# Expert matmuls one iteration nearer, one small load and other weight scaling in a chunked delta-rule kernel with gated experts

### Which function is being tuned?

```python
def step(W, inp):
    xt, vt = inp
    y = xt @ W.T
    err = y - vt
    gW = scale * (err.T @ xt)          # scale = 2 / (8 * 256)
    return (W - eta * gW, y)
...
xn = _layernorm(x, axis=-1)
v = xn @ Wkv[d:].T + bkv[d:]
s = scan(step, W0, (xn, v))            # over 1024 steps
...
logits = xn @ router_w.T + router_b    # 16 experts
gate = top 6 of softmax(logits), divided by their sum (+ 1e-10)
out = out + x @ expert_w[e] * gate[:, e:e + 1]   # for e in range(16), x is xn
out = out / acc[:, None] + 1e-10 * sum of top_p
...
x = x + s * _silu(out)
```

### What does the change do?

The experts run four chunks behind instead of five and their gating five instead of six; the loop begins at iteration 4, and the last four chunks' experts write to four banks that other steps no longer need. State and bias come in one load, issued ahead of the third part of x. The experts' scale comes from each expert's largest magnitude instead of its sum of squares; GpSimd makes the scaled weights, ScalarE their high part, both ahead of the loop. In the iteration that forms a group's gates, the chunk is gated after `third_factor` and `top_logits`. The order of the operations ahead of the loop and behind it is new.

```diff
-EXPERT_LAG, GATE_LAG = 5, 6
+
+EXPERT_LAG, GATE_LAG = 4, 5
...
-FIRST_ITER = 3
+FIRST_ITER = 4
...
+FIRST_PIECES = (0, 2, 4, 6, 9, 12, PIECES + AHEAD)
...
+
+        experts_bank = [e_bank[j % E_BANKS][:] for j in range(CHUNKS - 4)]
+        for bank in (t_bank[:].rearrange("p h c -> p (h c)"), gram_bank[:], power_bank[:], factor_bank[:]):
+            experts_bank.append(bank.rearrange("p (e c) -> p e c", e=EXPERTS))
...
@@ -305,9 +311,9 @@
         def _(sp):
             for n, (a, b) in enumerate(x_parts):
                 sp.dma_start(x_all[:, a:b, :], x_in[:, a:b, :]).then_inc(x_loaded[n], 16)
+                if n == 1:
+                    sp.dma_start(small[:], small_in).then_inc(small_loaded, 16)
                 if n == 2:
-                    sp.dma_start(bias_eta[:], bias_in.broadcast_to([P, VR + 1])).then_inc(small_loaded, 16)
-                    sp.dma_start(state_raw[:], state_in).then_inc(small_loaded, 16)
                     sp.dma_start(w_raw[:], expert_in).then_inc(w_loaded, 16)
...
+                pool.wait_ge(scale_step, 4)
                 wide = w_scale[:].unsqueeze(2).broadcast_to([P, EXPERTS, COLS])
-                nc.gpsimd.tensor_tensor(w_sq[:, h], w_raw[:, h], wide, ALU.mult).then_inc(w_scaled, 1)
+                nc.gpsimd.tensor_tensor(w_wide[:, h], w_raw[:, h], wide, ALU.mult).then_inc(w_scaled, 1)
 
             def low_weights(h):
                 pool.wait_ge(w_scaled, h + 1)
...
+                if g == 0:
+                    pool.wait_ge(scale_step, 5)
...
+            first_factor(5)
+            scaled_weights(0)
+            low_part(7)
+            scaled_weights(1)
             for k in range(FIRST_ITER, LAST_ITER):
                 for g in group_after(k, MARKED):
                     shift_logits(g)
                 if chunk(k + SQUARE):
                     first_factor(k + SQUARE)
-                for g in group_after(k, CHOSEN):
+                forming = group_after(k, CHOSEN)
+                for g in forming:
                     unscaled_gates(g)
-                if chunk(k - GATE_LAG):
+                if chunk(k - GATE_LAG) and not forming:
                     pairs(k - GATE_LAG)
                 if chunk(k + TURN):
                     low_part(k + TURN)
+                if chunk(k - GATE_LAG) and forming:
+                    pairs(k - GATE_LAG)
                 if chunk(k - GATE_LAG):
                     quarters(k - GATE_LAG)
...
-                if k == 3:
-                    scaled_weights(0)
-                    scaled_weights(1)
-                if k == 4:
+                if k == FIRST_ITER:
                     low_weights(0)
                     low_weights(1)
-                for n in range(EARLY_NORMS + 1, len(NORM_GROUPS)):
+                for n in range(LATE_NORMS, len(NORM_GROUPS)):
                     for i in range(NEWTON_STEPS):
-                        if STATS_ITER[NORM_GROUPS[n][1] - 1] + i == k:
+                        if STATS_ITER[NORM_GROUPS[n][1] - 1] + 1 + i == k:
                             newton_step(n, i)
 
 
-            before_silu(G52)
-            readout(G52)
             shift_logits(G62)
             unscaled_gates(G60)
-            pairs(CHUNKS - 7)
-            quarters(CHUNKS - 7)
-            product(G52)
-            output(G52)
             pairs(CHUNKS - 6)
             quarters(CHUNKS - 6)
...
-            def weight_squares():
-                act.wait_ge(w_loaded, 16)
-                nc.scalar.activation(w_sq[:].rearrange("p h e c -> p (h e c)"),
-                                     w_raw[:].rearrange("p h e c -> p (h e c)"), ACT.Square).then_inc(w_squared, 1)
+            def high_weights(h):
+                act.wait_ge(w_scaled, h + 1)
+                nc.scalar.activation(w_hi[:, h].rearrange("p e c -> p (e c)"), w_wide[:, h].rearrange("p e c -> p (e c)"),
+                                     ACT.Copy).then_inc(w_high, 1)
...
-            weight_squares()
...
+            high_weights(0)
+            normalize(8)
+            high_weights(1)
+            fourths_out(5)
...
-            def weight_norms():
-                dve.wait_ge(w_squared, 1)
-                nc.vector.tensor_reduce(sq_part[:], w_sq[:].rearrange("p h e c -> p e h c"), AX.XY,
-                                        ALU.add).then_inc(sq_ready, 1)
+            def largest_weights():
+
+                dve.wait_ge(w_loaded, 16)
+                nc.vector.tensor_reduce(largest[:], w_raw[:].rearrange("p h e c -> p e h c"), AX.XY, ALU.max,
+                                        apply_absolute_value=True).then_inc(largest_ready, 1)
 
...
                 if m == 0:
                     dve.wait_ge(norm_done, 1)
                 else:
-                    dve.wait_ge(scale_step, min(m, 5))
+                    dve.wait_ge(scale_step, min(m, 3))
                 if m == 0:
-                    ins = nc.vector.tensor_scalar(clamped[:], norm_ps, 2.0 ** -40, None, ALU.max)
+                    ins = nc.vector.tensor_scalar(clamped[:], norm_ps, 2.0 ** -20, None, ALU.max)
                 elif m == 1:
-                    ins = nc.vector.tensor_scalar(halved[:], clamped[:].bitcast(INT32), 1, None,
-                                                  ALU.logical_shift_right)
+                    ins = nc.vector.tensor_scalar(power[:].bitcast(INT32), clamped[:].bitcast(INT32), EXPONENT, None,
+                                                  ALU.bitwise_and)
                 elif m == 2:
-                    ins = nc.vector.tensor_scalar(shifted[:], halved[:], float(129 << 22), None, ALU.add)
+                    ins = nc.vector.reciprocal(rpower[:], power[:])
                 elif m == 3:
-                    ins = nc.vector.tensor_scalar(power[:].bitcast(INT32), shifted[:], EXPONENT, None, ALU.bitwise_and)
-                elif m == 4:
-                    ins = nc.vector.reciprocal(rpower[:], power[:])
-                elif m == 5:
                     ins = nc.vector.tensor_scalar(w_scale[:], rpower[:], W_TOP, None, ALU.mult)
                 else:
                     ins = nc.vector.tensor_scalar(unscale[:], power[:], 0.5 / (W_TOP * X_SCALE), None, ALU.mult)
...
-            def high_weights(h):
-                dve.wait_ge(scale_step, 7)
-                wide = w_scale[:].unsqueeze(2).broadcast_to([P, EXPERTS, COLS])
-                nc.vector.tensor_tensor(w_hi[:, h], w_raw[:, h], wide, ALU.mult).then_inc(w_high, 1)
...
-                nc.vector.tensor_tensor(prod[:, j % 3], e_bank[j % E_BANKS][:],
+                nc.vector.tensor_tensor(prod[:, j % 3], experts_bank[j],
                                         gate[:, j, :].unsqueeze(2).broadcast_to([P, EXPERTS, COLS]),
                                         ALU.mult).then_inc(gated, 1)
...
             newton_op(1, 0)
+            scaled_masks()
             newton_op(1, 1)
             early_low()
             newton_op(1, 2)
-            scaled_masks()
+            state_op(0)
             newton_op(1, 3)
+            masked_gram(0)
             newton_op(1, 4)
-            masked_gram(0)
-            for m in range(5, EARLY_OPS):
-                newton_op(1, m)
+            state_op(1)
+            masked_gram(1)
+            newton_op(1, 5)
+            state_op(2)
+            newton_op(1, 6)
+            state_op(3)
+            newton_op(1, 7)
+            state_op(4)
+            newton_op(1, 8)
             scaled_deviations(1)
-            masked_gram(1)
-            for m in range(5):
-                state_op(m)
...
+            masked_gram(4)
+            third_factor(3)
             statistics(9)
...
+                scale_op(m)
             for j in range(8, 12):
...
+            masked_gram(5)
             statistics(12)
+            third_factor(4)
...
+            update(3)
+            statistics(14)
+            statistics(15)
+            for j in range(12, 16):
+                mean_and_variance(j)
             top_logits(2)
+            top_logits(3)
             for k in range(FIRST_ITER, LAST_ITER):
                 routed, finished = group_after(k, CHOSEN), [g for g in range(GROUPS) if SILU_ITER[g] + 1 == k]
...
                     mark(g)
+                for n in range(LATE_NORMS, len(NORM_GROUPS)):
+                    if STATS_ITER[NORM_GROUPS[n][1] - 1] + 1 == k:
...
                     silu(g)
-                if chunk(k - GATE_LAG):
+                if chunk(k - GATE_LAG) and not routed:
                     gate_experts(k - GATE_LAG)
                 if chunk(k + PROD4):
                     third_factor(k + PROD4)
-                if k == 3:
-                    for m in range(7):
-                        scale_op(m)
-                if k == 4:
-                    high_weights(0)
-                    high_weights(1)
                 top_logits(k)
+                if chunk(k - GATE_LAG) and routed:
+                    gate_experts(k - GATE_LAG)
                 for j in fresh:
                     statistics(j)
                 update(k)
...
```

(171 more changed lines are left out.)

56 lines of the change are left out of this document (23 added, 33 removed).

### Where does the old version spend its time?

How to read it: one execution, slowest core, us unless ns; L and a number is a source line. 1 busy time by engine, 2 the same in 40 slices (tenths; PEclk the granted TensorE clock), 3 DMA queues, 4 the chain that set the end, 5 groups by cost and what they waited for, 6 DMA issues and landing times.

```text
span 281.1 us, 9502 instructions; the slowest of 8 cores (277.5 to 281.1 us)
## 1 busy us (share of the span) xinstructions
PE 262.2 (93%) x2849; PEld 254.3 (90%) x2849; DVE 233.1 (83%) x1094; ACT 152.6 (54%) x612; POOL 195.6 (70%) x488
## 2 busy tenths in 40 slices
PE   7698879999999999999999999999999999999880
PEld 7597868999999999999999999999999999999760
DVE  3677789989898989898998889898988796868874
ACT  1374545565655566656566665556665656564101
POOL 3112489778579876787778857987678767675684
PEclk9979999999999999999999999999999999999996
DMA  5799600000000000000000000000000000000000
GB/s 148 214 344 345 240 1 3 0 2 5 0 12 3 12 2 12 1 14 2 1 12 3 12 2 12 2 12 2 13 2 12 2 1 12 2 12 3 9 12 19
DMA packets 4369, 10.67 MB, mean 38 GB/s; under 512 B 864, under 2 KB 2912, under 8 KB 3424
## 3 DMA queue, kind: packets, MB, share of 16 engines
q1 hardware_dynamic: 4320, 10.07, 11.1%
HBM read 9.02 MB, written 1.05 MB: 36 GB/s over the span
## 4 chain that ended last, share of the span: by engine, by line
PE 78%; DVE 8%; issue 4%; POOL 4%; DMA 3%; ACT 1%; SPq 1%; POOLq 0%; DVEq 0%; ACTq 0%
PE e_bank L1279 26%; PE chain_bank L1245 8%; PE chain_bank L1259 6%; PE t_bank L1159 4%; PE factor_bank L1222 4%; PE power_bank L1197 4%; PE power_bank L1208 4%; PE factor_bank L1216 4%; DMA state_raw<-state_t 3%; PE chain_bank L1253 3%; PE eighth_bank L1230 2%; PE gram_bank L1185 2%; PE gram_bank L1186 2%; PE gram_bank L1188 2%; PE eighth_bank L1236 2%
## 5 line engine op out<-in xcount | busy, mean ns | idle before, releaser
L1279 PE MATMUL e_bank<-w_hi,xt_hi 128*128 128x256 f16 x256 | 67.2, 273 | 2.1 <-DVE prod L865 2.0
L1279 PE MATMUL e_bank<-w_hi,xt_lo 128*128 128x256 f16 x256 | 65.7, 273 | 0.0
L1279 PE MATMUL e_bank<-w_lo,xt_hi 128*128 128x256 f16 x256 | 64.4, 273 | 0.5 <-POOL w_lo L351 0.5
L404 POOL TENSOR_TENSOR pair<-prod 128x256 f32<-128x256 f32 x64 | 46.6, 728 | 25.2 <-DVE prod L865 25.2
L386 POOL TENSOR_TENSOR xt_lo<-xt,xt_hi 128x256 f16<-128x256 f32 x63 | 42.3, 672 | 15.4 <-ACT xt L564 12.9
L558 ACT ACTIVATE xt_hi<-t_bank 128x256 f16<-128x256 f32 x63 | 24.2, 384 | 47.4 <-PE t_bank L1159 47.4
L865 DVE TENSOR_TENSOR prod<-e_bank,gate 128x512 f32<-128x512 f32 x64 | 43.5, 680 | 0.3 <-issue 0.2
L1245 PE MATMUL chain_bank<-state_vr,xt 128*128 128x80 f32 x256 | 41.9, 260 | 0.3 <-DVE state_vr L856 0.3
L551 ACT ACTIVATE xs<-x_all,shift,root 128x256 f32<-128x256 f32 x64 | 38.0, 595 | 5.6 <-DVE shift L749 5.4
L1245 PEld LDWEIGHTS chain_bank<-state_vr,xt 128*128 128x128 f32 x256 | 38.0, 191 | 0.7 <-DVE state_vr L856 0.5
L1279 PEld LDWEIGHTS e_bank<-w_hi,xt_hi 128*128 128x128 f16 x256 | 33.1, 131 | 3.6 <-DVE prod L865 3.4
(11 more groups left out here) (131 smaller groups left out, 808.7 us busy)
## 6 DMA issues: line engine op xcount, KB each, us to landing
x_all<-x_rows SPq DMA_DIRECT2D x7, 1024.0 KB, 16.6
out_rows<-z_sum SPq DMA_DIRECT2D x15, 64.0 KB, 1.7
x_all<-x_rows SPq DMA_DIRECT2D x2, 256.0 KB, 3.5
x_all<-x_rows SPq DMA_DIRECT2D x1, 512.0 KB, 6.8
w_raw<-experts SPq DMA_DIRECT2D x1, 512.0 KB, 10.5
state_raw<-state_t SPq DMA_DIRECT2D x1, 80.0 KB, 9.6
out_rows<-z_sum SPq DMA_DIRECT2D x2, 32.0 KB, 1.5
bias_eta<-bias SPq DMA_DIRECT2D x1, 24.5 KB, 7.6
```

The costliest lines, as they stand in the source:

```text
L404: nc.gpsimd.tensor_tensor(pair[:, j % 3].rearrange("p e c -> p (e c)"), prod[:, j % 3, 0:half].rearrange("p e c -> p (e c)"), prod[:, j % ...
L1279: ins = nc.tensor.matmul(bank[:, own, :], x, w[:, own, :], start=(piece == 0), stop=(piece == PIECES - 1), skip_group_check=True)
```

### How fast was the old version?

| | |
|---|---|
| time, median of 3 runs | 282.72 us (282.59 to 282.89) |
| profiled execution's own time | 282.86 us, span 281.1 us |
| cores' spans | 277.5 to 281.1 us |
| PE busy | 262.2 us (93%), 2849 instructions |
| DVE busy | 233.1 us (83%), 1094 instructions |
| POOL busy | 195.6 us (70%), 488 instructions |
| ACT busy | 152.6 us (54%), 612 instructions |

### What was expected?

The prediction took TensorE to bound the loop at 3.79 us a chunk, with gains only at the two ends: 282.7 - 1.3 - 2.5 - 3.2 + 0.8 = 276.5 us, range 272.5 to 280.0 us.

### Did it help?

The edit cost 2.3% of the run time.

The changed kernel takes 289.21 us (median of 4 runs, 289.11 to 289.31); beside it the kernel before took 282.65 us. The ratio is 1.023, 95% interval 1.0201 to 1.0258: slower by 6.6 us, not faster by 6. Executions in which one die's cores all ran at a lower clock throughout (320.13 us for the kernel before) are left out of the times here.

What follows compares the result with a forecast made beforehand.

Steps and rivals of the forecast that it cites:

- opening, to update 2: the wait for the state load goes: Kernel start: one small load ahead of x's 512 KB part removes VectorE's 1.96 us wait for the state; 1.3 us gained.
- updates 2 to 7: less work for VectorE, experts in place of fills: Five chunks from 30.24 to 54.18 us: fewer scale operations, w_hi cast on ScalarE, expert matmuls for fills; 2.5 us gained.
- updates 7 to 62: wait for GpSimd's multiplication: Loop: VectorE can wait for GpSimd's multiply ahead of the update in 14 iterations; 0.8 us lost in all.
- tail: one chunk less, free banks, earlier gates: From 262.40 us to the end: less gating and summing, no bank wait, earlier gates; together 3.2 us gained.
- bad case: Loop: the wait falls fully on the update chain, 0.6 us in 14 iterations, giving 284.1 us; slower by over 0.2%: 0.07.
- the loop should keep its pace because its matmuls stay: Loop, 54.18 to 262.40 us: TensorE bounds it at 3.79 us a chunk, so three quarters of the time keeps its pace.
- The term of 1.2 us for the free banks: Tail: TensorE no longer waits for a product before 12 matmuls while VectorE stands; 1.2 us gained.
- One chunk less: Tail: one product and one sum fewer, 0.69 + 0.37 = 1.06 us gained.
- The term of 0.9 us for earlier gates and fewer GpSimd operations: Tail: earlier gates of the last group and fewer GpSimd operations give about 0.9 us.

### Why the prediction of a gain was wrong

Updates of the state are counted from 0, one for each chunk, and times between them are of each kernel's slowest core unless another is named. The four terms of the forecast against what was measured (us, minus is a gain):

| part | forecast | measured |
|---|---|---|
| opening, to update 2: the wait for the state load goes | -1.3 | -1.9 |
| updates 2 to 7: less work for VectorE, experts in place of fills | -2.5 | +4.8 |
| updates 7 to 62: wait for GpSimd's multiplication | +0.8 | +4.0 |
| tail: one chunk less, free banks, earlier gates | -3.2 | -0.6 |

**The main cause is the shorter lag, which puts GpSimd's multiplication in TensorE's way.** With experts and gating put back to five and six chunks behind, together with the old order of the gating and the old tails, and all the rest of the change kept, the kernel took 281.53 us instead of 289.21 us, a little less than the kernel before. With gating only five behind, the first chunk of each group of four is gated in the very iteration that forms the group's gates. The chain there is VectorE's gates, GpSimd's multiplication by the unscale factors, VectorE's product, and then TensorE, which needs the product's bank for its next expert matmul. TensorE waited for a product 14 times in the loop, 3.9 us in all, where the table of waits of the kernel before shows no such wait. With only GpSimd's multiplication left out, and the short lag and the new order of gating kept, it waited once, 0.2 us, updates 7 to 62 took 206.9 us instead of 212.3 us, and the kernel 283.29 us.

**The first step that failed: 0.8 us for the wait in all 14 iterations.** The prediction named this wait, and its bad case, 0.6 us in each iteration and 284.1 us in all, was near the mechanism; but it took a tenth of that for the likely case. The lag cost (212.25 - 206.49) / 14 = 0.41 us an iteration, 5.8 us in all, seven times the term. In such an iteration the late product is followed at once by TensorE's need of its bank, while the prediction looked for the damage at the state update only. Where GpSimd also had a Newton step ahead of the multiplication, the iteration took 4.70 us instead of 4.51 us. That the loop should keep its pace because its matmuls stay was the false premise. In such an iteration of the kernel before, the product ended only 0.3 us before TensorE needed the bank. It kept that time because its gates were of the group ahead; a new group's gates lay ready 1.95 us before the first product that used them.

**The second step that failed, and the largest in size: the stretch around the start of the loop, taken as 2.5 us of gain, lost 4.8 us.** From update 2 to update 7 it took 28.8 us instead of 23.9 us; all of the loss lies behind update 3, from where on it took 22.6 us instead of 17.0 us, 5.6 us more. A stand of TensorE of 1.49 us for VectorE, which made w_hi in the kernel before, did go; but the prediction did not follow what the moved work does in the other queues. (xs are a chunk's normalized rows and xt_hi and xt_lo the FP16 parts of its transpose, w_hi and w_lo those of the scaled expert weights; TensorE needs all of them.) GpSimd ran fifteen short operations for the norms ahead of an xt_lo, and TensorE stood 1.4 us at a Gram product. The first chunk's expert matmuls now stand in iteration 4, in front of the factors, and waited 1.2 us for w_lo. With xt_lo made ahead of most of those operations the time stayed (289.06 us): ScalarE then waited 0.99 and 0.52 us for GpSimd in the casts to w_hi, ahead of an xs and a fourth power, and TensorE stood 1.4 and 0.7 us for these. With w_lo made earlier alone the time fell to 288.38 us. With both, and the casts moved behind xs and the fourth power, three executions took 285.42, 285.45 and 287.57 us. The old lags alone gave back 2.5 us of the 5.6 us. On cores that kept full clock the stretch from update 3 took 17.0 us before, 21.2 us in the changed kernel, 18.7 us with the orders mended and 18.3 us with the old lags. No run has the mended orders and the old lags together, so it is not shown how far their gains overlap. The Trainium skill says in "PSUM — Partial Sum Buffer", section "Engine vs sequencer instructions": "ScalarE/VectorE/GpSimdE queues are strict FIFO." The traces agree: ScalarE's xs, whose inputs were complete at 35.8 us, started at 37.59 us, only after the cast that had waited 0.99 us.

**The clock took its share.** On seven of eight cores of the changed kernel TensorE's granted clock was 0.50 from 38 to 40 us, 1.2 of 2.4 GHz. On five of them it fell during or after the stand of 1.4 us, on two before 34 us, ahead of it, and the eighth stood 1.4 us too and kept its clock. That core had update 5 at 48.4 us, the slowest at 50.2 us. The kernel before had such a stretch on its slowest core, granted clock 0.50 from 14 to 16 us, after TensorE had waited 2.2 us behind the state load; another core waited 2.1 us and kept its clock. "TensorE: Matmul & The Clock Gate" in the Trainium skill (Part 1: The HAM clock gate) has it that the gate gives full or half rate by how busy the engine has been; the profiles show these two levels, but with the orders mended six of eight cores still had half clock between 34 and 36 us, one of them until 42 us with no stand over 0.3 us from 33 us on, so what brings it down on a given core stays open here.

**The third step that failed: the tail, taken as 3.2 us of gain, gave 0.6 us.** The term of 1.2 us for the free banks was wrong outright: with free banks and the old lags the tail was 18.74 us, before it was 18.70 us. TensorE's waits for a product in the tail fell from 2.0 to 0.8 us by the free banks, but VectorE had stood idle for GpSimd's quarters, 1.30 us before and 1.29 us with the free banks. One chunk less and the new order together gave 0.7 us. The new order made GpSimd wait 1.54 us for a silu and VectorE then 1.81 us for quarters; with GpSimd's product and output of that group moved behind the quarters the tail took 17.5 us, 1.2 us less than with the old lags, and the kernel 288.63 us. The term of 0.9 us for earlier gates and fewer GpSimd operations was not tested by itself.

**Right, and mis-sized.** One small load ahead of x did take the wait for the state away: the first masked Gram came at 10.95 us instead of 12.98 us, and update 2 came 1.9 us earlier on the slowest core, where the prediction had 1.3 us. Part of this is the slowest core's low clock: on a core of the kernel before that waited 1.90 us for the load and kept its clock, update 2 came at 28.7 us, in the changed kernel at 27.9 to 28.4 us. And it is a gain against late loads only: another core of the kernel before, whose load had landed in time, had update 2 at 26.9 us, sooner than any core of the changed kernel. Unforeseen was a gain in the loop of about 1.7 us: with the old lags put back, updates 7 to 62 took 206.5 us against 208.2 us before. The one lasting difference left in that stretch is that the guesses for the norms and their Newton steps come an iteration later, and an interval of 4.12 us, one in eight, became 3.75 us; no run moved them alone.

### What carries over to other kernels?

Before a pipeline is shortened, write down for each hand-over how long its input had been ready; an engine that is always busy may owe it to that slack. Here the bank had 0.3 us to spare and a new group's gates 1.95 us; with the second spent, the way through GpSimd and back (0.91 us from gates to product, 0.45 us without it) held TensorE. An operation moved to a less busy engine stands in that engine's queue ahead of others: look at what the busiest engine needs from behind it. More buffers help only if the wait was for the buffer and not for the engine that both share.

### What did the runs show that was not expected?

- A stand on TensorE taken away alone moved on without gain: 1.4 us before the Gram product became 1.4 and 0.7 us at two later kinds of matmul, at 289.06 us against 289.21 us.
- A GpSimd multiplication of 0.32 us, done once for each of the 17 groups, was worth 5.9 us of kernel time when it lay between two operations of VectorE.
- Cores of one execution differ by when, and for how long, their clock falls: with the orders ahead of the loop mended, five cores at half clock from 34 to 36 us were within 0.6 us of the two at full clock, and one at half clock until 42 us was 2.3 us behind the others (285.9 us against 283.0 to 283.6 us); the time is that one's.
